# Top-128 attention on one core: new orders on four engines, the maximum folded into a matmul, and one mask moved to ScalarE

**Profile.** One profiled execution on the slowest core, in us unless ns is written; L12 is line 12 of the kernel. 1 busy time (PEld: TensorE's weight loads), 2 busy tenths in 40 slices (PEclk: granted clock), 3 DMA queues, 4 the chain that ended last, 5 costly groups with the idle time before them and its releaser, 6 DMA issues. The chain is left out here.

```text
span 5037.6 us, 82707 instructions
## 1 busy us (share of the span) xinstructions
PE 4485.7 (89%) x24852; PEld 3424.1 (68%) x24852; DVE 3849.6 (76%) x7326; ACT 2933.5 (58%) x3142; POOL 1321.0 (26%) x3069
## 2 busy tenths in 40 slices
PE   8996799999979999999779799997999779998997
PEld 7883566666656666666556566665666569998997
DVE  5555899989989989999888899888999453334545
ACT  2222777777767777777667677776777224542002
POOL 0001343434323433333223243332343130000000
PEclk9996899999989999999999899999999989999998
DMA  5441101101111010111101010110100272225334
GB/s 176 157 144 45 28 25 41 44 23 43 29 34 40 28 39 27 43 40 29 35 22 40 23 43 20 47 39 21 43 26 19 81 225 85 104 106 180 94 95 169
DMA packets 259871, 321.70 MB, mean 64 GB/s; under 512 B 107216, under 2 KB 244784, under 8 KB 255216
## 3 DMA queue, kind: packets, MB, share of 16 engines
q1 hardware_dynamic: 247568, 286.83, 19.8%
q0 software_dynamic: 4832, 19.40, 1.2%
q10 hardware_dynamic: 6912, 9.44, 0.5%
HBM read 202.04 MB, written 113.54 MB: 63 GB/s over the span
## 5 line engine op out<-in xcount | busy, mean ns | idle before, releaser
L803 ACT ACTIVATE marks<-scores,now 128x2304 fp8e5<-128x2304 f32 x864 | 1909.6, 2210 | 58.8 <-DVE scores L840 41.1
L758 PE MATMUL ps_o<-probs,vals 128*65 128x384 f32 x3456 | 1254.6, 486 | 0.2 <-ACT probs L810 0.2
L810 ACT ACTIVATE probs<-ps_t 128x768 f32<-128x768 f32 x864 | 696.3, 806 | 926.9 <-PE ps_t L748 926.3
L728 PE MATMUL ps_s<-keys,q_rows 128*128 128x384 f32 x3456 | 855.7, 384 | 259.8 <-DVE scores L840 223.4
L743 PE MATMUL ps_t<-q_cols,keys 128*128 128x384 f32 x3456 | 1009.2, 373 | 0.0
L728 PEld LDWEIGHTS ps_s<-keys,q_rows 128*128 128x128 f32 x3456 | 628.4, 195 | 476.4 <-DVE scores L840 293.6
L840 DVE TENSOR_SCALAR_CACHE_REDUCE scores<-ps_s 128x1152 f32<-128x1152 f32 x576 | 776.3, 1348 | 158.3 <-PE ps_s L728 135.8
L875 DVE MAX8 segment_top<-low 128x8 f32<-128x576 f32 x1152 | 787.7, 745 | 12.9 <-DVE low L868 3.3
L868 DVE SCALAR_TENSOR_TENSOR low<-marks,scores 128x2304 f32<-128x2304 fp8e5 x288 | 732.7, 2544 | 0.7 <-ACT marks L803 0.7
L748 PE MATMUL ps_t<-shift,ones 128*128 128x384 f32 x1728 | 729.5, 422 | 0.0
L743 PEld LDWEIGHTS ps_t<-q_cols,keys 128*128 128x128 f32 x3456 | 641.7, 191 | 127.0 <-issue 73.9
(11 more groups left out here) (235 smaller groups left out, 6063.8 us busy)
## 6 DMA issues: line engine op xcount, KB each, us to landing
scratch_h<-h SPq DMA_DIRECT2D x16, 2304.0 KB, 7.6
h_raw<-scratch_h SPq DMA_DIRECT2D x192, 192.0 KB, 2.4
q_rows<-scratch_q_hi SPq DMA_DIRECT2D x192, 96.0 KB, 2.4
q_rows<-scratch_q_lo SPq DMA_DIRECT2D x192, 96.0 KB, 2.5
q_cols<-scratch_q_hi SPq DMA_DIRECT2D x192, 96.0 KB, 2.4
q_cols<-scratch_q_lo SPq DMA_DIRECT2D x192, 96.0 KB, 2.4
x_raw<-in_x POOLq DMA_DIRECT2D x12, 768.0 KB, 5.4
scratch_q_hi<-part_hi SPq DMA_DIRECT2D x48, 192.0 KB, 1.9
```

Source lines behind the costliest of these rows:

```text
L728: last = nc.tensor.matmul(ps_s[:, c, 0:UQ], q_rows[:, u % 2, part, j * P:(j + 1) * P], keys[:, u // UNITS_PER_HEAD % 2, (h * 3 + c) * UQ:( ...
L758: last = nc.tensor.matmul(ps_o[0:D + 1, 0:UQ], vals[:, head, 2 * p + c], probs[:, (u * CHUNK_PAIRS + p) % 2, c], start=p == 0 and c == 0, ...
L803: nc.scalar.activation(marks[:, slot], scores[:, slot], ACT.Sign, bias=now[:, u % RING, j, 0:1], scale=-1.0, accum_out=count[:, u % RING, ...
L810: nc.scalar.activation(probs[:, n], ps_t[n][:, :, 0:UQ], ACT.Exp, scale=1.0 / RANGE).then_inc(exped.sem, 1)
```

**Starting point.**

| what | value |
|---|---|
| median time of 3 runs | 5045.31 us (5043.66 to 5045.76) |
| the profiled execution, its own time | 5039.3 us |
| its span in the trace | 5037.6 us |
| busy over the span: PE / DVE / ACT / POOL | 4485.7 / 3849.6 / 2933.5 / 1321.0 us |
| granted TensorE clock, mean | 0.961 |

**Task.**

```python
scores = jnp.einsum('bhnd,bhmd->bhnm', q, k) * DHEAD ** (-0.5)
kth = jax.lax.top_k(scores, TOPK)[0][..., -1:]          # TOPK = 128
masked = jnp.where(scores >= kth, scores, jnp.finfo(scores.dtype).min)
attn = jax.nn.softmax(masked, axis=-1)
o = jnp.einsum('bhnm,bhmd->bhnd', attn, v)
```

**Change tried.**

- `keys_one` is a copy of the keys' high part with two rows of ones below it. The product of the queries' low part with the keys (now their high part alone) and the addition of minus the row maximum, two matmuls of 384 columns for each chunk, become one matmul over 66 rows. The maxima are turned into rows by three small matmuls and copied by ScalarE (`make_shift`) into the two rows below the queries' low part.
- The mask of the third tile of each unit is no longer written by VectorE in fp8: ScalarE writes `relu((kth - score) * 2^80)` in bf16 (`mask_last`), and a matmul with minus the unit matrix adds it.
- ScalarE instead of VectorE copies the result out of PSUM (`move_out`).
- The scores kept in SBUF are three buffers: four units deep for the first tile, three for the other two (before: four for all).
- The windows of TensorE, ScalarE, VectorE, GpSimd and SyncE get new orders. ScalarE's exponentials begin one window earlier.

```diff
+KEPT_RINGS = (4, 3, 3)
...
+NEAR_TILES = UNIT - 1
 CHUNK_PAIRS = TILES // 2
...
-        scores = sb("scores", [P, SLOTS, N])
+        scores = [sb(f"scores{j}", [P, KEPT_RINGS[j], N]) for j in range(UNIT)]
         marks = sb("marks", [P, SLOTS, N], FP8)
...
         low = sb("low", [P, N])
         probs = sb("probs", [P, 2, 2, UQ])
-        shift = sb("shift", [P, 2, UQ], F32R)
-        ones = sb("ones", [P, P], F32R)
...
+        minus_unit = sb("minus_unit", [P, P], BF16)
         unit = sb("unit", [P, P])
-        own_tile = sb("own_tile", [6, UNIT, P])
...
+                sp.dma_start(keys_one[0:D, h % 2].bitcast(F32), t["k_hi"][bass.ds(hh * D, D), :]).then_inc(keys_loaded[h % 2].sem, 16)
...
                 cols = u % UNITS_PER_HEAD * UQ
-                for part, name in enumerate(("q_hi", "q_lo")):
-                    for copy in range(2):
+                for part, copy, name in ((0, 0, "q_hi"), (0, 1, "q_hi"), (1, 0, "q_lo"), (1, 1, "q_lo")):
+                    if buf is q_rows or part == 0 or copy == 0:
...
-                if (k + 4) % UNITS_PER_HEAD == 0 and there(k + 4, turn):
-                    sp.wait_ge(summed.sem, upto(summed, k - 3, CHUNK_PAIRS, CHUNK_PAIRS - 1, turn))
-                    load_head((k + 4) // UNITS_PER_HEAD, turn)
                 if k >= 0 and there(k + 2, turn):
...
+                if (k + 4) % UNITS_PER_HEAD == 0 and there(k + 4, turn):
+                    sp.wait_ge(summed.sem, upto(summed, k - 3, CHUNK_PAIRS, CHUNK_PAIRS - 1, turn))
+                    load_head((k + 4) // UNITS_PER_HEAD, turn)
...
             def window(k, turn):
-                if there(k + 1, turn):
-                    start_search(k + 1, turn)
-                if there(k, turn):
-                    move_threshold(k, 0, turn)
                 if there(k - 2, turn):
                     pool.wait_ge(judged.sem, upto(judged, k - 2, 1, 0, turn))
                     wait_apart(pool)
                     nc.gpsimd.partition_all_reduce(all_verdict[:], verdict[:], P, bass.bass_isa.ReduceOp.add).then_inc(agreed.sem, 1)
+                if there(k + 1, turn):
+                    start_search(k + 1, turn)
+                if there(k, turn):
+                    move_threshold(k, 1, turn)
                 if there(k - 1, turn):
                     place_ranks(k - 1, turn)
-                if there(k, turn):
-                    move_threshold(k, 1, turn)
...
-                if half == 2 * UNIT - 1:
-                    turn_maxima(u - 2, turn)
...
                     pe.wait_ge(cols_loaded[u % 2].sem, upto_slot(cols_loaded, u, turn))
-                    pe.wait_ge(masked.sem, upto(masked, u, UNIT, UNIT - 1, turn))
+                    pe.wait_ge(masked.sem, upto(masked, u, NEAR_TILES, NEAR_TILES - 1, turn))
+                    pe.wait_ge(last_masked.sem, upto(last_masked, u, 1, 0, turn))
                 pe.wait_ge(exped.sem, upto(exped, u, CHUNK_PAIRS, p - 2, turn))
                 for c in range(2):
                     out, chunk = bank[:, c], slice((2 * p + c) * P, (2 * p + c + 1) * P)
-                    for part in range(2):
-                        nc.tensor.matmul(out[:, 0:UQ], keys[:, head, chunk], q_cols[:, u % 2, part], start=part == 0, stop=False)
-                    for j in range(UNIT):
+                    nc.tensor.matmul(out[:, 0:UQ], keys[:, head, chunk], q_cols[:, u % 2, 0], start=True, stop=False)
+                    for j in range(NEAR_TILES):
                         nc.tensor.matmul(out[:, j * P:(j + 1) * P], marks[:, u % RING * UNIT + j, chunk], unit8[:], start=False, stop=False)
+                    nc.tensor.matmul(out[:, NEAR_TILES * P:UQ], steep_marks[:, u % 2, chunk], minus_unit[:], start=False, stop=False)
                     if p == 0 and c == 0:
                         pe.wait_ge(shift_made.sem, upto(shift_made, u, 1, 0, turn))
-                    last = nc.tensor.matmul(out[:, 0:UQ], ones[:], shift[:, u % 2], start=False, stop=True)
+                    last = nc.tensor.matmul(out[:, 0:UQ], keys_one[:, head, chunk], q_cols[0:D + 2, u % 2, 1], start=False, stop=True)
                 last.then_inc(turned.sem, 1)
...
             def turn_maxima(u, turn):
                 if there(u, turn):
                     pe.wait_ge(neg_made.sem, upto(neg_made, u, 1, 0, turn))
-                    pe.wait_ge(shift_made.sem, upto(shift_made, u - 1, 1, 0, turn))
-                    nc.tensor.matmul(ps_s[0:2 * UNIT, 0, UQ:512], neg_max[:, u % RING].bitcast(F32), unit[:], start=True, stop=True).then_inc(neg_turned.sem, 1)
+                    pe.wait_ge(kept.sem, upto(kept, min(u + 2, UNITS - 1) if turn is None else u + 2, 2 * UNIT, 2 * UNIT - 1, turn))
+                    for j in range(UNIT):
+                        last = nc.tensor.matmul(ps_s[0:2, j, UQ:512], neg_max[:, u % RING, j].bitcast(F32), unit[:], start=True, stop=True)
...
             def window(k, turn):
-                next_unit, after = there(k + 1, turn), there(k + 2, turn)
-                if next_unit:
-                    score(k + 1, 4, turn)
-                for p in range(CHUNK_PAIRS):
-                    if p == 1:
-                        if next_unit:
-                            score(k + 1, 5, turn)
-                        else:
-                            turn_maxima(k - 1, turn)
+                def both(p):
                     if there(k - 2, turn):
-                        turned_scores(k - 2, p, turn)
-                        if p >= 1:
-                            weighted(k - 2, p - 1, turn)
-                    if p in SCORES_AFTER and after:
-                        score(k + 2, SCORES_AFTER.index(p), turn)
+                        weighted(k - 2, p, turn)
+                        if p + 2 < CHUNK_PAIRS:
+                            turned_scores(k - 2, p + 2, turn)
+
+                def score_if(u, half):
+                    if there(u, turn):
+                        score(u, half, turn)
+
                 if there(k - 2, turn):
-                    weighted(k - 2, CHUNK_PAIRS - 1, turn)
+                    turned_scores(k - 2, 0, turn)
+                    turned_scores(k - 2, 1, turn)
+                score_if(k + 1, 3)
+                both(0)
+                both(1)
+                score_if(k + 1, 4)
+                both(2)
+                score_if(k + 1, 5)
+                both(3)
+                both(4)
+                turn_maxima(k - 1, turn)
+                both(5)
+                score_if(k + 2, 0)
+                both(6)
...
+            def mask_last(u, turn):
+                act.wait_ge(settled.sem, upto(settled, u, 1, 0, turn))
+                act.wait_ge(turned.sem, upto(turned, u - 2, CHUNK_PAIRS, CHUNK_PAIRS - 1, turn))
+                wait_apart(act)
+                nc.scalar.activation(steep_marks[:, u % 2], kept_scores(u, NEAR_TILES), ACT.Relu,
+                                     bias=steep_kth[:, u % 2:u % 2 + 1], scale=-STEEP).then_inc(last_masked.sem, 1)
+
+            def make_shift(u, turn):
+                act.wait_ge(neg_turned.sem, upto(neg_turned, u, 1, 0, turn))
+                nc.scalar.activation(q_cols[D:D + 2, u % 2, 1].rearrange("p (j x) -> p j x", j=UNIT),
+                                     ps_s[0:2, :, UQ:512], ACT.Copy).then_inc(shift_made.sem, 1)
+
+            def move_out(u, turn):
+                act.wait_ge(summed.sem, upto(summed, u, CHUNK_PAIRS, CHUNK_PAIRS - 1, turn))
+                act.wait_ge(out_stored.sem, upto(out_stored, u - 1, 1, 0, turn))
+                nc.scalar.activation(out_rows[:], ps_o[0:D + 1, 0:UQ], ACT.Copy).then_inc(out_moved.sem, 1)
+
             def window(k, turn):
-                tiles = [(u, r, j) for u, r in ((k, 0), (k - 1, 2), (k, 1)) for j in range(UNIT)]
-                for p, (u, r, j) in enumerate(tiles):
+                tiles = [(k - 1, 2, 1), (k, 1, 0), (k, 1, 1), (k, 1, 2), (k - 1, 2, 2), (k + 1, 0, 0), (k + 1, 0, 1), (k, 2, 0), (k + 1, 0, 2)]
+                for i, (u, r, j) in enumerate(tiles):
                     if there(u, turn):
                         count_tile(u, r, j, turn)
-                    if there(k - 3, turn):
-                        exp_pair(k - 3, p, turn)
+                    if i < UNIT and there(k - 3, turn):
+                        exp_pair(k - 3, CHUNK_PAIRS - UNIT + i, turn)
+                        if i == UNIT - 1:
+                            move_out(k - 3, turn)
+                    if i == UNIT - 1 and there(k - 2, turn):
+                        mask_last(k - 2, turn)
+                    if i >= UNIT and there(k - 2, turn):
+                        exp_pair(k - 2, i - UNIT, turn)
+                if there(k - 1, turn):
+                    make_shift(k - 1, turn)
 
             windows(act, window)
 
         @block.vector
         def _(dve):
             own = Own(own_dve)
-            for st in (kept, shift_made, masked, out_moved):
+            for st in (kept, shift_made, masked, last_masked, out_moved):
```

(106 more changed lines are left out.)

13 lines of the change are left out of this document (5 added, 8 removed).

**Estimate beforehand.** TensorE set the pace before; after the change all three engines need about 29.5 us a unit. ScalarE's 29.6 + 2.5 us of waits = 32.1 us, 2.6 less, over 96 units 250 us: 5045 - 250 = 4795 us (4690 to 4930).

**Effect.** Run time went up by 2.2%.

The changed kernel took 5149.64 us (median of 4 runs, 5141.56 to 5165.77) against 5044.49 us for the kernel before (median of 4). The ratio is 1.0216, with a 95% interval of 1.0189 to 1.0243: it is slower by 2.2%, where 5% faster was forecast.

What follows compares the result with a forecast made beforehand.

Steps and rivals of the forecast that it cites:

- the 2.5 us of waits a unit: ScalarE's waits in each unit, added to its 29.6 us of work to give 32.1 us a unit.
- ScalarE's work, 29.6 us: ScalarE's work a unit after gaining a mask (2.1 us) and two copies (0.5 us each).
- 1.5 us lost at the turn of a unit: ScalarE awaits the last weighted matmuls, copies out and masks, while TensorE cannot begin the next turned scores: 1.5 us.
- 1 us where a threshold must be moved in time: The threshold's first move must answer within about one count and two exponentials: 1 us lost a unit.
- The place of the first: The turn of a unit, where ScalarE waits and TensorE cannot begin the next turned scores; 1.5 us estimated lost.
- TensorE sets the pace, since ScalarE's exponentials mostly wait for it: In the kernel before, TensorE, busy 32.4 us a unit, was the limit; ScalarE's exponentials idled 115.6 of 500 us.
- The sizes of the parts: Per unit: TensorE saves 3.1 us; VectorE loses 1.42, 0.55 and 0.54 us; ScalarE gains a 2.1 us mask, two 0.5 us copies.
- the forecast of 32.1: Length of a unit in us after the change, 29.6 + 2.5, which is 2.6 us less than before.
- The repairs, which the prediction took as unchanged: Repairs in some units were to stay as they are, since the scores by query do not change.
- The way to the other side that the prediction named: ScalarE waits over 5 us at each unit's turn; a unit takes 35.3 us, kernel 5110 us; slower given 0.06.

**Why the prediction was wrong.**

The prediction was 4,795 us, 4,690 to 4,930; the kernel took 5149.64 us, 2.2% longer than before.

**The main cause of the outcome is TensorE's clock.** In the new order TensorE issues the first two pairs of chunks of a unit's turned scores before the fourth half of the next scores by query, so it reaches them before VectorE and ScalarE have made the masks. It stands idle there, 3.41 us in a turn at 1,000 us, and behind this wait the granted clock was 0.50 (1.2 GHz) for some 6 us, in which a chunk of the turned scores takes 1.09 us instead of 0.59. The matmuls of that time feed both VectorE (its wait for scores rose from 16.5 to 55.8 us in 500 us) and ScalarE, so the whole unit becomes longer, 36 to 38 us instead of 34.8. When 12 useless matmuls were put into the idle time, the clock of the stretch stayed at 1.00, and the kernel took 5002.79 us, 0.7% less than the kernel before and 2.8% less than without them. That is 146 us for the clock, more than the whole loss of 105 us, and it is why the kernel became slower at all. It is less than half of the 355 us by which the forecast missed. The Trainium skill, TensorE: Matmul & The Clock Gate, section "HAM oscillation — how this bites in real kernels", tells of the same thing where matmuls wait for DMA in each turn of a loop: every burst then starts at the low clock. The trace agrees, with a clock of 0.50 to 0.71 in the 2 us behind each of the ten long waits of the stretch, though the wait here is for another engine and not for DMA.

**The term that failed is the 2.5 us of waits a unit.** The prediction took ScalarE's work, 29.6 us, and added 1.5 us lost at the turn of a unit and 1 us where a threshold must be moved in time. The work came out (29.6 us); the waits of ScalarE were 6.3 us a unit in the changed kernel and still 4.9 us at full clock. At the turn its waits for the last weighted matmuls and for the settled verdict made 2.8 us a unit (38.8 us in 13.9 units), and 2.7 us at full clock, instead of 1.5. Another 1.0 us a unit went into waiting for the row maxima, which had no term, and 1.8 us (1.0 us at full clock) into counts that waited for VectorE's copies of the scores and not for a threshold. The place of the first was right: TensorE too idles exactly there, 2.8 us a unit for the masks (38.2 us in 13.9 units). What was left out altogether is that TensorE comes back at half speed. The sum had every matmul at the full clock, and the rows of before showed 1.00 throughout.

**The step "TensorE sets the pace, since ScalarE's exponentials mostly wait for it" was wrong.** With the merged matmul alone in the old orders TensorE was busy 31 us less in 500 us and nothing was gained: 76 units took 34.67 us in the mean, before 34.70, and the kernel as a whole took 5111.42 us, 1.48% longer; the 68 us more in its trace lay in 14 units behind a wait for a load of queries (50 us) and in the repairs (20 us). ScalarE's waits only showed that ScalarE was not the limit. VectorE did not pace it alone either: with one of its masks cut to 128 columns, 1.3 us a unit, the kernel gained 0.57% and the unit 0.3 us. TensorE and VectorE hand one set of PSUM banks back and forth for the six halves of the scores, and each was near full; the row of VectorE's copies ended its idle time with TensorE, and that of the scores ended theirs with VectorE. That such handovers set the pace fits these rows and was not isolated; which of them sets the 34.8 us of before is open.

**The sizes of the parts were right.** The mask on ScalarE took 2.21 us (forecast 2.1), the copies 0.49 and 0.48 (0.5 each). At full clock a chunk takes TensorE 0.59 us, and took it 0.75 us before (one chunk read in each trace), so 2.9 us less in the 18 chunks of a unit (3.1 forecast). With the third mask put back on VectorE the changed kernel took 5321.6 us, 3.4% more, so moving it was right too. And 17 of 88 units of the changed kernel took 32.2 to 33.0 us, next to the forecast of 32.1; in 700 to 1200 us, where each was looked at, those were units in which the clock held and VectorE did not pause.

**What is left of the miss** is the larger part. Of the 355 us between 4,795 and 5149.64 us the clock explains 146 us. In the run with 12 useless matmuls, at full clock, units took 34.2 us and not 32.1, which is 2.1 x 96 = 202 us. There VectorE waited 32.1 us in 500 us for scores, 2.2 us a unit, and stood 1.2 us a unit where it reads the verdict, a pause that the rows of before already showed (16.7 us in 500 us) and the sum passed over. No run took either of the two away, so what makes a unit 34.2 us long at full clock stays open. The repairs, which the prediction took as unchanged, cost a little more: five units with one took 291.2 us in sum before and 307.5 us after, 16 us.

**The way to the other side that the prediction named**, ScalarE waiting over 5 us at each turn, came near in time (5,110 us) by luck. ScalarE waited 2.8 us a unit there, 1.8 us of it for the copy out, but it was not what made the kernel slower: with the clock full the same ScalarE work fits into 34.2 us.

**What to carry to other kernels.**

Where an order of work makes TensorE wait once in each turn of a loop, look at the granted clock of the few us behind the wait, not at its mean over a stage, and price the turn with matmuls at half speed; a mean of 0.94 hid 2.8% of the time here. Taking work from an engine that another holds back can bring nothing: with the merged matmul alone, 3 us of TensorE work less a unit, a unit took 34.67 us instead of 34.70. Look also at single units, not only at the total: the 1.5% by which that kernel was slower lay in 14 units behind a wait for a load and in five repairs. Before a saving is counted, ask by an experiment which engine a unit follows; idle time of a third engine does not tell.

**What was not expected of the hardware.**

Matmuls that compute nothing can pay: 12 of them in each unit, about 2.3 us of TensorE time, made the changed kernel 2.8% faster, and 22 made it 1.9% faster. After waits of 2.8 to 4.0 us the clock was low in the next 2 us in all ten turns of a 500 us stretch, and after waits of 1.5 to 1.7 us in one of four; in the run with 12 matmuls, waits for masks of up to 1.6 us remained and the stretch kept 1.00. The wait need not be at one place: with the wait for masks gone, TensorE idled 2.2 to 3.1 us before the scores nine times in the stretch, each time with 0.50 to 0.79 in the next 2 us, and the clock of the stretch was 0.96. Nor does the length alone decide: with the merged matmul in the old orders, five waits of 2.0 to 2.3 us for VectorE's copies were each followed by 2 us at full clock.

VectorE's pause before the masks shows no releaser and comes in most units but not in all: 2.0 to 2.2 us in 8 of 14 units before the change and 1.6 to 2.5 us in 9 of 14 after (16.7 and 18.5 us in 500 us). It stands where VectorE reads the verdict and steps over the code of the repair. In the kernel with the merged matmul alone, where the masks follow the search for the largest values and not a copy of scores, only 2.1 us in 500 us were left of it, and the units were no shorter. What makes the pause up was not tried.
